# An eight-core attention kernel: how values are copied and placed, who computes norms, and how the first tile and the value bias are set up

### What is the reference?

```python
# layer 0: relu projections, a query mask, no output projection
q, k, v = relu(x @ Wq + bq), relu(ctx @ Wk + bk), relu(ctx @ Wv + bv)
x = layernorm(softmax(where(mask, q k / sqrt(8), 1e-9)) v + x) * gamma + beta
# layer 1: x attends to itself; layer 2: x attends to ctx
x = layernorm(x + (softmax((x Wq + bq)(x Wk + bk) / sqrt(8)) (x Wv + bv)) Wo + bo)
x = layernorm(x + (softmax((x Wq + bq)(ctx Wk + bk) / sqrt(8)) (ctx Wv + bv)) Wo + bo)
x = layernorm(x + relu(x @ W1 + b1) @ W2 + b2)
```

### What was edited?

From the fourth tile on, ScalarE copies a tile's values in one instruction to a new buffer Vn, and four transfers from SBUF to SBUF put them in place in Vx, whose last two dimensions change order. ScalarE takes the norms of the first 18 tiles (12 before). VectorE writes the normalised sums of layer 0 into PSUM and adds the residual from there. The value bias of layer 0 is laid as three bf16 rows that sum to it. The first tile's keys are taken and spread by VectorE. The other bias products move to ScalarE and GpSimd, the turn back takes 114 columns, and GpSimd computes the roots between its two halves of the keys.

```diff
+MOVED_FROM = 3
+NORMS_ON_ACT = G - 6
 FCH = FF // P
-B_V_AT = (2, 9)
-B_V_ADDED_AT = (4, 10)
+V_ROWS = 3 * 32
+USED = (HP - 1) * 32 + 2 * VC
+B_V_AT = (2, 3)
...
+        b_v_rows = sb("b_v_rows", [V_ROWS, P])
+        b_v_out = sb("b_v_out", [P, ATTN - 1, D])
+        lay_bias = sb("lay_bias", [V_ROWS, P], BF16)
...
-        Vx = sb("Vx", [P, SLOTS, 2, PAIRS, 2, VC])
+        Vx = sb("Vx", [P, SLOTS, 2, 2, VC, PAIRS])
+        Vn = sb("Vn", [P, 2, 2, VC, PAIRS])
...
+        def weighed_at(g):
+            at = Y_AT if g.layer or g.par == 0 else Y_AT + P
+            return tail_bank[:, at:at + P]
...
-            return Vx[e * S:(e + 1) * S, g.slot, b, :, e, 0:DH]
+            return Vx[e * S:(e + 1) * S, g.slot, b, e, 0:DH, :].rearrange("p d c -> p c d")
...
-            return n < TILES or n < 2 * TILES and n % 2 == 0
+            return n < NORMS_ON_ACT
...
+            def move_values(g):
+                sp.wait_ge(v_ready, g.n)
+                if g.n >= SLOTS:
+                    sp.wait_ge(pv_done, g.n - SLOTS + 1)
+                for b in range(2):
+                    for e in range(2):
+                        sp.dma_start(Vx[e * S:(e + 1) * S, g.slot, b, e, :, :], Vn[b * S:(b + 1) * S, g.par, e, :, :])\
+                            .then_inc(v_moved[g.par], 16)
+            sp.dma_start(first_q[:, :], a["first_q"]).then_inc(first_q_loaded, 16)
             sp.dma_start(mask_i[:, :], a["mask"].rearrange("(t q) -> t q", q=P)).then_inc(mask_loaded, 16)
-            sp.dma_start(first_q[:, :], a["first_q"]).then_inc(first_q_loaded, 16)
             load_turned(0)
...
-            sp.wait_ge(scored, 3)
-            load_later(1)
-            sp.wait_ge(scored, 4)
-            load_x(1)
-            sp.wait_ge(scored, 6)
-            load_later(2)
-            sp.wait_ge(scored, 8)
-            sp.dma_start(w_1[:, :], a["weights"][:, W_1:W_2]).then_inc(w_ff_loaded, 16)
-            sp.wait_ge(scored, 10)
-            sp.dma_start(w_2[:, :, :].rearrange("p c d -> p (c d)"), a["weights"][:, W_2:W_2 + FF])\
-                .then_inc(w_ff_loaded, 16)
+            for n in range(MOVED_FROM, G):
+                if n in LATER:
+                    sp.wait_ge(scored, n)
+                    load_by(LATER[n])
+                move_values(Tile(n))
...
-                        pe.wait_ge(b_v_loaded, 16)
-                    last = nc.tensor.matmul(v_at(g), ident[:, 0:1].to_broadcast([P, P]), lay_bias[:, :],
+                        pe.wait_ge(b_v_laid, 3)
+                    last = nc.tensor.matmul(v_at(g), one[0:V_ROWS, :].to_broadcast([V_ROWS, P]), lay_bias[:, :],
...
+                if g.n >= MOVED_FROM:
+                    pe.wait_ge(v_moved[g.par], moves(g.n))
+                else:
+                    wait_values(pe, max(g.n, 1))
...
-                                Vx[:, g.slot, b, h * HP + c, :, :], PT[:, g.par, h, c, b * S:(b + 1) * S],
+                                Vx[:, g.slot, b, :, :, h * HP + c], PT[:, g.par, h, c, b * S:(b + 1) * S],
...
-                    last = nc.tensor.transpose(tail_bank[:, h * P:(h + 1) * P], OT[:, g.par, h, :], ident[:, :])
+                    last = nc.tensor.transpose(tail_bank[:, h * P:h * P + USED], OT[0:USED, g.par, h, :],
+                                               ident[0:USED, 0:USED])
...
-                pe.wait_ge(shift_ready[0], B_V_AT[n] + 1)
-                nc.tensor.matmul(score_banks[:, 0, (n + 2) * P:(n + 3) * P], b_v(n + 1).to_broadcast([P, P]),
+                wait_values(pe, B_V_AT[n] + 1)
+                nc.tensor.matmul(proj_bank[:, IN_AT:IN_AT + P], b_v(n + 1).to_broadcast([P, P]),
...
+            def copy_b_v(n):
+                act.wait_ge(b_v_projected, n + 1)
+                nc.scalar.activation(b_v_out[:, n, :], proj_bank[:, IN_AT:IN_AT + P], ACT.Copy).then_inc(b_v_copied, 1)
...
+            def take_values_to_move(g):
+                act.wait_ge(projected, g.n + 1)
+                if g.n >= MOVED_FROM + 2:
+                    act.wait_ge(v_moved[g.par], moves(g.n - 2))
+                else:
+                    act.wait_ge(v_ones, 3)
+                nc.scalar.activation(Vn[:, g.par, :, 0:DH, :],
+                                     v_at(g).rearrange("p (c e d) -> p e d c", e=2, d=DH),
+                                     ACT.Relu if g.layer == 0 else ACT.Copy).then_inc(v_ready, 1)
...
-            act.dma_start(w_v0[:, :], a["weights"][:, 0:D]).then_inc(w_v0_loaded, 16)
             act.wait_ge(lay_zeroed, 1)
-            act.dma_start(lay_bias[0:1, :], a["b_v0"].rearrange("(a n) -> a n", a=1)).then_inc(b_v_loaded, 16)
+            for n in range(3):
+                act.dma_start(b_v_rows[32 * n:32 * n + 1, :], a["b_v0"].rearrange("(a n) -> a n", a=1))\
+                    .then_inc(b_v_loaded, 16)
             act.wait_ge(consts_set, 1)
             nc.scalar.activation(table_loaded[:, :], neg_half[:, :], ACT.Exp)
+            act.dma_start(w_v0[:, :], a["weights"][:, 0:D]).then_inc(w_v0_loaded, 16)
             act.wait_ge(first_k_loaded, 16)
...
-                take_values(Tile(i + 2), 0)
-                take_values(Tile(i + 2), 1)
+                take_values_to_move(Tile(i + 2))
...
+                if g.layer:
+                    to = attn[:, g.par, :, :].rearrange("p (c e) d -> p c e d", e=2)
+                else:
+                    to = weighed_at(g).rearrange("p (c e d) -> p c e d", e=2, d=DH)
...
-                    this, old = attn[:, g.par, :, :].rearrange("p h d -> p (h d)"), state[:, g.tile, :]
-                nc.vector.tensor_tensor(an.z[:, g.slot, :], this, old, ALU.add).then_inc(an.z_ready, 1)
+                    old = state[:, g.tile, :]
+                nc.vector.tensor_tensor(an.z[:, g.slot, :], weighed_at(g), old, ALU.add).then_inc(an.z_ready, 1)
...
+            def take_first_keys():
+                dve.wait_ge(first_keys, 1)
+                dve.wait_ge(first_k_loaded, 16)
+                nc.vector.tensor_scalar(KT[:, 0, :], k_at(Tile(0)), b_k(0), 0.0, ALU.add, ALU.max)\
+                    .then_inc(first_taken, 1)
             def spread_first_keys():
-                dve.wait_ge(k_ready, 1)
+                dve.wait_ge(first_taken, 1)
                 dve.wait_ge(own_set, 1)
-                nc.vector.tensor_tensor(Kx[:, 0, 0, :, :], KT[:, 0, 0:S].unsqueeze(1).to_broadcast([P, OWN, S]),
-                                        own_head[:, :].unsqueeze(2).to_broadcast([P, OWN, S]), ALU.mult)\
-                    .then_inc(first_spread, 1)
+                keys = KT[:, 0, :].rearrange("p (b k) -> p b k", k=S).unsqueeze(2).to_broadcast([P, 2, OWN, S])
+                own = own_head[:, :].unsqueeze(1).unsqueeze(3).to_broadcast([P, 2, OWN, S])
+                nc.vector.tensor_tensor(Kx[:, 0, :, :, :], keys, own, ALU.mult).then_inc(first_spread, 1)
...
+            def lay_b_v():
+                def part(n):
+                    rows = slice(0, V_ROWS - 32 * n)
+                    nc.gpsimd.tensor_copy(lay_bias[rows, :], b_v_rows[rows, :]).then_inc(b_v_laid, 1)
+                def rest(n):
+                    rows = slice(0, V_ROWS - 32 * (n - 1))
+                    pool.wait_ge(b_v_laid, n)
+                    nc.gpsimd.tensor_tensor(b_v_rows[rows, :], b_v_rows[rows, :], lay_bias[rows, :],
+                                            ALU.subtract).then_inc(b_v_rest, 1)
+                    pool.wait_ge(b_v_rest, n)
+                pool.wait_ge(b_v_loaded, 48)
+                part(0)
+                rest(1)
+                part(1)
+                rest(2)
+                part(2)
...
+            def add_b_v(n):
+                pool.wait_ge(b_v_copied, n + 1)
+                pool.wait_ge(shifts_added, 1)
+                row = wide[:, R_OUT + n, :]
+                nc.gpsimd.tensor_tensor(row, row, b_v_out[:, n, :], ALU.add).then_inc(rows_ready, 1)
...
-                    spread_keys(Tile(i + 2))
+                    spread_keys(Tile(i + 2), (0,))
                 if i == 2:
                     add_shifts()
                 if exists(i - 3):
                     root(an, i - 3)
                     shift_by(Tile(i - 3))
+                if exists(i + 2):
+                    spread_keys(Tile(i + 2), (1,))
+                if i - 1 in B_V_AT:
+                    add_b_v(B_V_AT.index(i - 1))
```

More of the change, by code:

```diff
@@ L55 @@
 X_HALF = TILES // 2
+LATER = {3: "1", 4: "x", 6: "2", 8: "w_1", 10: "w_2"}
 class Tile:
@@ L103, in build @@
         tile_of = sb("tile_of", [P, TILES], BF16)
-        lay_bias = sb("lay_bias", [P, P])
+        b_v_rows = sb("b_v_rows", [V_ROWS, P])
+        b_v_out = sb("b_v_out", [P, ATTN - 1, D])
+        lay_bias = sb("lay_bias", [V_ROWS, P], BF16)
         state = sb("state", [P, TILES, D])
@@ L162, in build @@
         b_v_loaded = sem("b_v_loaded")
+        b_v_laid = sem("b_v_laid")
+        b_v_rest = sem("b_v_rest")
         one_set = sem("one_set")
@@ L174, in build @@
         b_v_projected = sem("b_v_projected")
+        b_v_copied = sem("b_v_copied")
```

(96 more changed lines are left out.)

### Where does the old version spend its time?

How to read it: one execution, slowest core, us unless ns; L and a number is a source line. 1 busy time by engine, 2 the same in 40 slices (tenths; PEclk the granted TensorE clock), 3 DMA queues, 4 the chain that set the end, 5 groups by cost and what they waited for, 6 DMA issues and landing times.

```text
span 114.7 us, 4944 instructions; the slowest of 8 cores (113.9 to 114.7 us)
## 1 busy us (share of the span) xinstructions
PE 107.7 (94%) x1796; PEld 88.6 (77%) x1796; DVE 100.2 (87%) x257; ACT 92.9 (81%) x298; POOL 80.4 (70%) x186
## 2 busy tenths in 40 slices
PE   6989999999999999999999999999999999999920
PEld 6868798777777678777898778987789789999910
DVE  5255997999999999999999999999999965978991
ACT  2448787999999999999999999999998867687700
POOL 5225415859888898888889788797786524998661
PEclk9999999999999999999999999999999999999995
DMA  3888223002030020000000000000000000000111
GB/s 68 145 266 248 107 69 88 12 6 71 0 95 5 6 91 6 3 6 0 0 6 0 9 0 3 6 6 0 6 0 3 6 0 6 6 23 23 44 47 46
DMA packets 3977, 4.38 MB, mean 38 GB/s; under 512 B 361, under 2 KB 3314, under 8 KB 3954
## 3 DMA queue, kind: packets, MB, share of 16 engines
q1 hardware_dynamic: 3664, 3.87, 12.2%
q10 hardware_dynamic: 290, 0.21, 0.8%
HBM read 3.55 MB, written 0.52 MB: 36 GB/s over the span
## 4 chain that ended last, share of the span: by engine, by line
PE 55%; DVE 20%; issue 9%; POOL 7%; DMA 5%; SPq 1%; POOLq 1%; DVEq 0%
PE pt_bank L442 14%; PE score_banks L430 10%; PE ot_bank L458 8%; DVE row_max L816 6%; DMA xcT<-turned 5%; PE ot_bank L482 3%; PE tail_bank L472 3%; PE proj_bank L410 3%; PE proj_bank L387 3%; DVE shifted L824 3%; PE tail_bank L491 3%; PE proj_bank L395 3%; DVE a_z L866 2%; POOL f_rstd L1018 2%; PE proj_bank L525 2%
## 5 line engine op out<-in xcount | busy, mean ns | idle before, releaser
L1009 POOL TENSOR_TENSOR Kx<-KT,own_head 128x256 f32<-128x256 f32 x47 | 28.5, 627 | 14.9 <-ACT KT L664 14.6
L816 DVE TENSOR_REDUCE row_max<-score_banks 128x16 f32<-128x1024 f32 x24 | 28.9, 1204 | 3.8 <-PE score_banks L430 3.6
L824 DVE TENSOR_TENSOR shifted<-score_banks,row_max 128x512 f32<-128x512 f32 x48 | 30.9, 685 | 0.8
L692 ACT ACTIVATE PT<-pt_bank 128x512 f32<-128x512 f32 x48 | 29.0, 603 | 1.8 <-PE pt_bank L442 1.3
L442 PE MATMUL pt_bank<-ident,shifted 128*128 128x128 f32 x192 | 29.8, 278 | 0.4
L442 PEld LDWEIGHTS pt_bank<-ident,shifted 128*128 128x128 f32 x192 | 21.6, 141 | 2.9 <-DVE shifted L824 1.8
L683 ACT ACTIVATE Vx<-proj_bank 64x64 f32<-64x64 f32 x88 | 19.6, 223 | 0.8
L458 PEld LDWEIGHTS ot_bank<-PT,Vx 128*18 128x18 f32 x768 | 11.2, 97 | 8.8 <-issue 8.6
L430 PE MATMUL score_banks<-Kx,QT 32*64 32x256 f32 x384 | 16.6, 399 | 0.2
L458 PE MATMUL ot_bank<-PT,Vx 128*18 128x64 f32 x768 | 15.4, 221 | 0.0
L1018 POOL TENSOR_TENSOR a_rstd<-a_var_eps,neg_half 128x1 f32<-128x1 f32 x24 | 13.6, 567 | 2.0
(11 more groups left out here) (123 smaller groups left out, 214.1 us busy)
## 6 DMA issues: line engine op xcount, KB each, us to landing
wide_rows<-wide SPq DMA_DIRECT2D x1, 704.0 KB, 9.5
xcT<-turned SPq DMA_DIRECT2D x1, 512.0 KB, 7.4
state<-x SPq DMA_DIRECT2D x2, 256.0 KB, 6.2
w<-weights SPq DMA_DIRECT2D x2, 256.0 KB, 2.9
out<-state SPq DMA_DIRECT2D x8, 64.0 KB, 1.5
w_kqv<-weights SPq DMA_DIRECT2D x2, 192.0 KB, 2.6
xcT<-turned SPq DMA_DIRECT2D x1, 256.0 KB, 6.1
with_w_k<-first_k ACTq DMA_DIRECT2D x1, 137.0 KB, 2.5
```

Of the source, the lines that this page charges most:

```text
L692: nc.scalar.activation(PT[:, g.par, h, :, :].rearrange("p c q -> p (c q)"), pt_bank[:, :], ACT.Exp, scale=SCALE).then_inc(pt_ready[h], 1)
L816: nc.vector.tensor_reduce(row_max[:, g.par, :, :].rearrange("p g (r h) -> p (g r) h", h=OWN), every, AX.X, ALU.max).then_inc(max_ready, 1)
L824: nc.vector.tensor_tensor(shifted[:, g.par, h, :, :].rearrange("p (r h) k -> p r h k", h=OWN), scores(h), top.to_broadcast([P, 2, OWN, S]) ...
L1009: last = nc.gpsimd.tensor_tensor(Kx[:, g.par, b, :, :], keys, own, ALU.mult)
```

### What were the times without the change?

| what | value |
|---|---|
| time, median of 2 runs | 117.22 us (116.53 to 117.9) |
| the profiled execution | 116.5 us, span of its slowest core 114.7 us |
| TensorE matmul / weight load busy | 94% / 77% |
| VectorE, ScalarE, GpSimd busy | 87%, 81%, 70% |
| chain that ended last | PE 55%, DVE 20%, issue 9%, POOL 7%, DMA 5% |

### What happened to the run time?

Slower: a run takes 0.78% more time than it did.

The changed kernel takes 118.17 us (median of 34 executions, 116.53 to 119.56), the kernel before 116.59 us (33 executions, 116.28 to 117.9). The ratio is 1.0078, 95% interval 1.0053 to 1.0103: slower by 0.8%. Readings from the changed kernel are taken from cores 0 to 3, or name their core.

What follows compares the result with a forecast made beforehand. The prediction took the kernel to be bound by a loop of three nearly full engines, TensorE, VectorE and ScalarE. Its terms, 1.3 + 0.5 + 0.8 = 2.6 us, took 117.2 to 114.6 us, range 112.4 to 119.0.

Steps and rivals of the forecast that it cites:

- counted together as nothing: At the start: first scores earlier, but w_v0 issued after the table load; both together taken as no change in time.
- the table load: At the start, on ScalarE's queue: what w_v0 would be issued behind; no time of its own given.
- The value bias: TensorE, layer 0: bias matmul in bf16 in place of float32, 0.16 us in eight tiles, 1.3 us.
- VectorE's shorter residual in layer 0: VectorE, layer 0: residual reading PSUM at 245 ns against 469 from SBUF; 0.2 us less per tile, outside the sum.
- The turn of attn: TensorE, sixteen tiles: held 0.26 us; a less loaded VectorE should give back some, 0.8 us in all.
- The turn back: TensorE, 24 tiles: two passes of 0.11 us take 114 columns for 128; 0.02 us each, 0.5 us.
- The strided value weights: TensorE's 768 value weight loads: if their 11.2 us doubled, half hidden, the kernel takes about 120 us; chance 0.25.
- ScalarE's relief: ScalarE: four value copies become one, some 0.6 us per tile free, six norms using 3 us; alone buys little.
- the transfers: On-chip moves of values in the loop: about three loop periods from copy to use, so no wait expected.

### Why was the prediction wrong?

The prediction was 114.6 us, faster by 2%; the kernel became 0.8% slower (1.0053 to 1.0103). The main cause is one load at the start. The value weight of layer 0, w_v0, went from second place on ScalarE's queue to fifth, behind three bias rows; issued at 2.44 us in place of 1.20, it came behind two loads of inputs, of 128 and 256 KB, that SyncE had issued from 1.65 us on, landed 7.2 us after its issue on core 0, and left TensorE idle for 2.6 us there, between 0.5 and 2.7 us on seven of the eight cores. With that one line put back the ratio to the kernel before was 0.9992 (0.9936 to 1.0048) in place of 1.0078; with only that order put into the kernel before, the ratio was 1.0226 (1.0097 to 1.0355).

- **The step that failed: the start was "counted together as nothing".** The prediction had the first scores come earlier and w_v0 later, and set the two against each other without a number. The first scores did not come earlier: they started at 5.77 to 6.59 us by core, 5.52 to 6.02 before. And the scores of tile 1 (the second tile), the first that follow the value projection, moved from 9.07 to 9.87 us (eight cores) to 9.60 to 12.88. The prediction also named the wrong obstacle, the table load: with w_v0 issued right after the table load but behind only one row, at 1.87 us, the kernel before took 116.83 us, no change. The step from 1.87 to 2.44 us costs, as SyncE issues the 256 KB in between, at 2.0 to 2.2 us. The Trainium skill, "DMA: Bandwidth & Descriptors", Issuing engines are not separate DMA queues, says that transfers started by ScalarE, SyncE or GpSimd run on the same 16 DMA engines and interleave. The traces agree: the same 64 KB took 3.3 to 3.9 us by core when issued at 1.20 us, 3.7 to 5.4 at 1.87 to 1.90, and 5.2 to 7.6 at 2.43 to 2.57 in the changed kernel. That it was SyncE's loads that held w_v0 up is read from these times and from the order of landing; no run held those loads back.
- **The slowest core was not thought of.** The load lands at a different time on each core, and the clock fell after the wait on some. The median core went from 114.25 to 114.0 us, the slowest from 114.7 to 116.0, and the metric is the slowest.
- **The value bias was mis-sized.** The prediction gave 1.3 us to laying the value bias of layer 0 in bf16, 0.16 us a tile. Its matmul did shrink from 0.22 to 0.06 us in the chain. But with the float32 bias put back (and w_v0 and the mask loaded as before), the stretch from the scores of tile 1 to the end was 103.6 us against 103.4: 0.2 us, where the six bias matmuls in that stretch should have given 1.0. Laying the bf16 rows held TensorE at the start as soon as w_v0 was early again, by 0.4 to 0.9 us on five cores; with the mask loaded first too it was 0.3 to 1.6 us on six and 4.2 us on a seventh.
- **What bound the loop was read from the wrong stretch.** The prediction's busy times, with TensorE never at rest, were of 64 to 84 us, in layers 1 and 2; in the second half of layer 0 the chain ran over VectorE. On core 0 of the kernel before (chain of waits, start us, us) it goes from row maxima to residual and round again, in a period of 3.62 us:

```profile
31.73 1.20 DVE row_max L816
...
34.17 0.25 DVE inv_sum L845
34.41 0.40 DVE a_z L866
34.82 0.20 DVE attn L852
35.02 0.21 DVE a_stats L876
...
35.35 1.20 DVE row_max L816
```

  After the change, the chain of core 3 is TensorE's there, in a period of 3.48 us from one score to the next:

```profile
31.15 0.69 PE score_banks L470 x16
...
33.99 0.60 PE pt_bank L482 x4
...
34.63 0.69 PE score_banks L470 x16
```

  Here lies most of what the loop gained: on core 3 the scores of tile 10 came 17.39 us after those of tile 5, 18.41 before, 1.0 us of the 1.4; the tiles before them gave 0.1 us and those behind 0.3. The prediction named VectorE's shorter residual in layer 0 and gave it no term of its own. The residual that reads PSUM (228 ns for 469) shortened VectorE's round. The same 3.48 us stood with values copied in place and the norms back, so these are not the source, and no bias matmul of layer 0 runs any more at the time of the lines shown. That it is the residual alone was not tried by a run of its own; the narrower turn back and the bias products moved off VectorE went with it.
- **The turn of attn gave nothing.** The prediction had a less loaded VectorE give back 0.8 us of this transpose on TensorE in layers 1 and 2. In the chain it took 0.26 us before and 0.26 after. The turn back, of 114 columns in place of 128, went from 0.22 to 0.20 us as forecast.
- **The strided value weights were no danger.** The prediction gave a chance of 0.25 to a doubling of the time of TensorE's value weight loads, which now read at a stride of 32 bytes. A mean load went from 97 to 114 ns and the stage from 0.57 to 0.59 us per tile; with the old order of Vx it was 0.57 again. The Trainium skill, "SBUF — State Buffer", Door 1: The DMA port swizzle, has a penalty for each access that crosses to a new 16-byte line; the trace agrees in sign, and the size here is 0.02 us per tile.
- **ScalarE's relief bought nothing, where the forecast had little, and the transfers cost next to nothing.** With the values copied in place and the norms back (w_v0 early in both) the time was 116.53 against 116.87 us, within the intervals, and the stretch from the scores of tile 1 to the end 103.2 against 103.4 us on core 2.

In sum the loop gained 1.4 to 1.5 us where the forecast had 2.6, in the main on a term that the forecast did not have, and the start took it and more. With w_v0, the mask's load and the float32 bias put back, the kernel is at 116.28 us, ratio 0.9949 (0.9914 to 0.9985). Why only 0.5% reaches the time, where this kernel's loop gained 1.2 us, is partly open: most cores then span 112.4 to 113.8 us, but in about half of the executions one core or two stay at 114.8 to 115.2, and the profile shows one such core whose first scores took 1.16 us in place of 0.69.

### What carries over to other kernels?

A small load issued 1.2 us later at the start landed 3 to 5 us later here, as a big load of another queue got ahead of it: order the first loads, over both queues together, by when TensorE needs them, and put loads that are needed late behind. With a time set by the slowest of eight cores, look at the spread of the cores at the first synchronised step, not only at one core. And read what bounds the loop in each stage, since VectorE bound a part of layer 0, at 3.62 us a tile, that a stretch of the later layers did not show.

### What did the hardware show?

The loads of the two queues landed in the order of their issue: in all 64 core traces of the eight kernels w_v0, issued on ScalarE's queue at 1.20 to 2.57 us, landed after those of SyncE's three loads of turned inputs that were issued before it and ahead of those issued after it.

After the rest for w_v0 the clock fell on some cores and not on others. On core 0 of the changed kernel a rest of 2.56 us left the granted clock at 1.00; on core 4 one of 2.71 us was followed by 0.50, the lower level of 1.2 GHz, and the sixteen score matmuls there took 1.16 us in place of 0.69. The busy times of core 4 (from:to, us, PE, PEld, DVE, ACT, POOL, clock):

```profile
12.00:14.00 2.00, 2.00 (x22) 0.91 (x21) 0.00 (x0) 1.47 (x5) 1.19 (x2) 0.50 0.30 121
```

The length of the rest alone does not decide: in the kernel before with w_v0 behind three rows, a wait of 1.87 us on core 3 was followed by 0.50, and one of 1.96 us on core 7 by 1.00.

The same 1.16 us stood at the first scores of four cores of eight with w_v0 put back, and there the first matmul after the kernel's warm-up matmuls had come at 4.2 to 4.5 us, later than on the other four (3.6 to 3.8). This did not hold elsewhere: in the changed kernel four cores with that matmul at 4.1 to 4.2 us took 0.69 us for the first scores, and with the float32 bias back a core with it at 3.50 us took 1.16. The view of the clock shows 1.00 in those first microseconds, so that it was the clock there too is read from the duration alone. The Trainium skill, "TensorE: Matmul & The Clock Gate", What's actually happening, says that the throttled state is the default and that activity releases it. The fall on core 4 agrees; core 0, with a rest nearly as long, kept its clock at 1.00.
